# Quarter-wise low parts of x on VectorE, two h turns moved in front of the second score tile, and three batches of roots at the end

**Trace summary.** How to read it: one execution, slowest core, us unless ns; L and a number is a source line. 1 busy time by engine, 2 the same in 40 slices (tenths; PEclk the granted TensorE clock), 3 DMA queues, 4 the chain that set the end, 5 groups by cost and what they waited for, 6 DMA issues and landing times.

```text
span 472.3 us, 7291 instructions
## 1 busy us (share of the span) xinstructions
PE 452.4 (96%) x2340; PEld 376.6 (80%) x2340; DVE 363.2 (77%) x525; ACT 239.4 (51%) x385; POOL 234.0 (50%) x229
## 2 busy tenths in 40 slices
PE   8899979999999999999999999999999999999990
PEld 7788867788887888878887888878887888888780
DVE  4885688768886798668886798758886798788977
ACT  6674354751469125861369225761369224765531
POOL 1231046241558418671458517671557616653576
PEclk9999999999999999999999999999999999999997
DMA  8999045613023350526014360526014260056013
GB/s 257 339 298 237 7 108 115 223 21 70 3 65 136 101 123 0 158 89 157 0 33 167 93 130 0 155 68 177 1 34 168 76 125 2 22 168 168 1 44 134
DMA packets 58268, 50.44 MB, mean 107 GB/s; under 512 B 23680, under 2 KB 40832, under 8 KB 58240
## 3 DMA queue, kind: packets, MB, share of 16 engines
q1 hardware_dynamic: 58240, 50.09, 37.9%
HBM read 28.58 MB, written 20.97 MB: 105 GB/s over the span
## 4 chain that ended last, share of the span: by engine, by line
PE 83%; DVE 7%; issue 3%; ACT 3%; DMA 1%; SPq 1%; POOL 0%; DVEq 0%; ACTq 0%; POOLq 0%
PE acc L408 29%; PE out_ps L408 28%; PE sc_ps L408 13%; PE pT_ps L529 4%; PE pT_ps L443 3%; PE acc L485 1%; PE acc L486 1%; DVE pT_s L1046 1%; DMA xf<-xT 1%; ACT pT_s L780 1%; PE pT_ps L408 1%; DVE xf L1195 1%; PE pT_ps L454 1%; PE pT_ps L616 1%; DVE hf L981 1%
## 5 line engine op out<-in xcount | busy, mean ns | idle before, releaser
L1310 POOL TENSOR_TENSOR s<-s,rden 128x1024 f32<-128x1024 f32 x28 | 58.1, 2077 | 129.2 <-DVE rden L1041 129.2
L408 PE MATMUL acc<-x_s,w_s 128*128 128x512 f32 x384 | 96.9, 400 | 0.0
L408 PE MATMUL out_ps<-wo_s,act_s 128*128 128x512 f32 x360 | 91.3, 399 | 0.5 <-DVE act_s L975 0.4
L408 PEld LDWEIGHTS acc<-x_s,w_s 128*128 128x128 f32 x384 | 71.1, 190 | 15.5
L408 PEld LDWEIGHTS out_ps<-wo_s,act_s 128*128 128x128 f32 x360 | 65.6, 188 | 14.5 <-issue 0.6
L774 ACT ACTIVATE s<-s 128x1024 f32<-128x1024 f32 x28 | 29.7, 1062 | 77.2 <-DVE s L1030 77.2
L408 PEld LDWEIGHTS sc_ps<-k_bd,q_s 128*128 128x128 f32 x360 | 46.9, 190 | 5.8 <-DVE s L1030 3.0
L408 PE MATMUL sc_ps<-k_bd,q_s 128*128 128x256 f32 x360 | 48.2, 283 | 2.6 <-DVE s L1030 2.6
L408 PE MATMUL out_ps<-act_s,wq_s 128*128 128x512 f32 x192 | 48.2, 399 | 0.3 <-DVE act_s L985 0.3
L408 PE MATMUL acc<-act_s,wq_s 128*128 128x512 f32 x192 | 47.9, 399 | 0.0
L1333 POOL TENSOR_TENSOR r<-r,bcast 128x512 f32<-128x512 f32 x28 | 36.5, 1304 | 21.8 <-ACT r L796 20.8
(11 more groups left out here) (166 smaller groups left out, 742.6 us busy)
## 6 DMA issues: line engine op xcount, KB each, us to landing
h_scr<-h_turn SPq DMA_DIRECT2D x32, 256.0 KB, 4.4
r<-h_scr SPq DMA_DIRECT2D x28, 256.0 KB, 2.7
out<-r SPq DMA_DIRECT2D x28, 256.0 KB, 2.0
xf<-xT SPq DMA_DIRECT2D x6, 1024.0 KB, 5.6
xf<-xT SPq DMA_DIRECT2D x8, 256.0 KB, 5.1
cw_b<-cw_scr SPq DMA_DIRECT2D x6, 256.0 KB, 4.0
hf<-w SPq DMA_DIRECT2D x4, 256.0 KB, 4.5
h_turn<-wkT SPq DMA_DIRECT2D x4, 256.0 KB, 6.4
```

The lines of the kernel that those rows point to most:

```text
L408: mm = pe.matmul(out_ap, stat(a, k), mov(b, k), start=first and k == ks[0] and j == 0, stop=last and k == ks[-1] and j == 2)
L1310: pool.tensor_tensor(p, p, rden[:, t, :].unsqueeze(2).to_broadcast((P, HEADS, KEYS)), ALU.mult).then_inc(p_norm, PART)
```

**Starting point.**

| what | value |
|---|---|
| time, median of 3 (lowest to highest) | 475.38 us (474.43 to 476.31) |
| the profiled execution: its time / its span | 474.13 us / 472.3 us |
| granted TensorE clock, mean | 0.989 |
| PE busy | 452.4 us, 96% of the span |
| DVE busy | 363.2 us, 77% |
| ACT busy | 239.4 us, 51% |
| POOL busy | 234.0 us, 50% |
| chain that ended last | PE 83%, DVE 7%, issue 3%, ACT 3%, DMA 1% |

**Task.**

```python
def layer0(ctx, x, W, b):
    ti = softmax(x @ ctx.T) @ ctx                 # 64 keys
    return tanh(concat([x, ti]) @ W + b) + x      # W is 1024 x 512
def layer1(h, ctx, Wq, bq, Wk, bk, Wv, bv, Wo, bo, gamma, beta):
    Q, K, V = heads(h @ Wq.T + bq), heads(ctx @ Wk.T + bk), heads(ctx @ Wv.T + bv)
    a = softmax(Q @ K.T / sqrt(32)) @ V           # 16 heads of 32
    y = h + merge(a) @ Wo.T + bo
    return (y - mean(y)) * rsqrt(var(y) + 1e-5) * gamma + beta
```

**Change tried.** ScalarE's, VectorE's, TensorE's and GpSimd's programs change in the setup, and ScalarE's and GpSimd's in `finish`. VectorE takes all four low parts of block 0's x (GpSimd took two of them), TensorE waits for them quarter by quarter, and the split of the first quarter of wk goes in front of the first context product's. Two of block 0's four `h_bias` and `turn` move in front of the scores' first tile; the other two turns move behind `shifted(first, 0, 1)`. In `finish` the roots of tiles 2 to 5 are taken in two batches, each with a semaphore.

```diff
@@ TensorE, layer0_scores
-                pe.wait_ge(x_hi, st.at(d, PER_BLOCK))
-                pe.wait_ge(x_lo, st.at(d, PER_BLOCK))
                 for k in ks:
+                    pe.wait_ge(x_hi, st.at(d, PART * (k + 1)))
+                    pe.wait_ge(x_lo, st.at(d, PART * (k + 1)))
@@ ScalarE, finish
                     if n < 2:
                         act.wait_ge(root6_step, ROOT_STEPS)
+                    elif n < 4:
+                        act.wait_ge(root6b_step, ROOT_STEPS)
...
-                for c in range(CHUNKS):
+                for c in range(2):
                     attended7_hi(1, c)
-                for n in (2, 3, TILES):
+                normalise_tail(2)
+                for c in range(2, CHUNKS):
+                    attended7_hi(1, c)
+                for n in (3, TILES):
                     normalise_tail(n)
@@ ScalarE, setup
             x_split(first, 0, range(CHUNKS))
+            split_hi("wk", (0,))
             context_hi(0, cw_out[:, HI, 0, :], sc_ps[:, 0:D])
-            split_hi("wk", (0,))
             context_hi(1, cw_out[:, HI, 1, :], sc_ps[:, D:2 * D])
...
+            h_bias(first, 0, 0)
+            h_bias(first, 0, 1)
             scores0(first, 1)
+            h_bias(first, 0, 2)
+            h_bias(first, 0, 3)
             probs_exp(first, 0, 0)
             probs0_exp(first, 1)
             context_hi(K_PARTS + 1, v_out[:, HI, 1, :], out_ps[0])
             probs0_T(first, 1)
-            for c in range(CHUNKS):
-                h_bias(first, 0, c)
@@ VectorE, setup
-            x_split(first, 0, (2, 3))
+            x_split(first, 0, range(CHUNKS))
+            split_lo("wk", (0,))
             context_lo(0, cw_out[:, :, 0, :], sc_ps[:, 0:D])
-            split_lo("wk", (0,))
...
+            turn(first, 0, 0)
+            turn(first, 0, 1)
             shifted(first, 0, 0)
             probs0(first, 1)
             context_lo(K_PARTS + 1, v_out[:, :, 1, :], out_ps[0])
             sums(first, 0, 0)
-            for c in range(CHUNKS):
-                turn(first, 0, c)
             shifted(first, 0, 1)
+            turn(first, 0, 2)
+            turn(first, 0, 3)
@@ GpSimd, finish
                 affine(st, 0, 0)
+                pool.wait_ge(ln_stats, st.at(0, PER_BLOCK))
+                roots(2, 4, root6b_step)
                 affine(st, 0, 1)
-                pool.wait_ge(ln_stats, st.at(0, PER_BLOCK))
                 pool.wait_ge(stats7_step, 4)
-                roots(2, 6, root7_step)
+                roots(4, 6, root7_step)
                 affine(st, 0, 2)
@@ GpSimd, setup
-            x_split(first, 0, (0, 1))
```

More of the change, by code:

```diff
@@ L216, in build @@
         root_step, consts_made = sem("root_step"), sem("consts_made")
-        centred7_done, root6_step, root7_step = sem("centred7_done"), sem("root6_step"), sem("root7_step")
+        centred7_done, root6_step, root6b_step, root7_step = (sem(n) for n in ("centred7_done", "root6_step", "root6b_step", "root7_step"))
         ROOT_STEPS = 9
```

**Outcome.** Run time went down by 1.5%.

The changed kernel takes 467.86 us (median of 6 runs, 467.43 to 468.42) against 474.91 us (6 runs beside it) before: a ratio of 0.9846, 95% interval 0.9828 to 0.9865, 7.05 us less. The forecast of 472.2 us lies 4.3 us above the measured time, and the low end of its range, 470.6 us, still 2.7 us above it.

A forecast was written before the change was run, and what follows sets the result against it. The prediction took TensorE to bound the kernel nearly everywhere (PE busy 96% of the span), so savings count only where it waits: 475.38 - 2.8 - 0.3 - 0.1 = 472.2 us, range 470.6 to 474.4 us.

The forecast's parts named there:

- The missed term: Layer 0's scores: TensorE's earlier start counted in the setup only, worth no more than wk's earlier low parts; nothing for later blocks.
- The mis-sized term: Setup's end, moved biases and turns: TensorE gains 2.6 us, VectorE's chain up to 3.1 us less late turns; counted 2.8 us.
- the two late turns: Two turns behind the second shift in the setup; their time was to be subtracted from VectorE's gain of up to 3.1 us.
- The 3.1 us: VectorE in the setup: the second maximum can start at about 62.4 us instead of 65.51 us, 3.1 us earlier.
- TensorE's floor: Third tile of scores: TensorE cannot start before its own queue is through at 65.43 us, so it gains 2.6 us.
- The setup: Kernel start: VectorE through wk's low parts about 0.4 us sooner; counted 0.3 us, some of which may be absorbed.
- The end: In `finish`: VectorE's closing chain stays as it was; only GpSimd's affines gain, 0.1 us in the sum.
- GpSimd's affines: Kernel end: they move up by half a microsecond, worth 0.2 us at most, 0.1 us in the sum.
- The roots: Kernel end: the joint batch's roots are there at 458.76 us, well before VectorE's final chain takes them.
- The way it might have gone wrong: Early biases and turns delay layer 0's copy and first maximum about 1 us each, among other delays: 476.5 us; slower 0.06.

**Why the prediction was wrong.**

**Outcome and cause.** The change made the kernel 7.05 us faster (467.86 us, 0.9846 of before), where 3.2 us had been forecast. Two causes carry it. Moving block 0's biases and turns out of the way of the second score tile gives 3.9 to 4.4 us: put back in the changed kernel they cost 3.9 us, and made alone in the kernel before they gain 4.4 us. The wait of TensorE for the low parts of x quarter by quarter gives 1.6 to 1.9 us, in the blocks behind the first two: taken back there it costs 1.6 us, made alone it gains 1.9 us. The setup's low parts of x are worth less than a microsecond and are not clear of noise: with them shared again between VectorE and GpSimd the median rose by 0.4 us, and the ranges overlap. The finish was not run alone; by the traces it gives some 0.25 us. The leads of the changed kernel in the two traces add up to the 6.7 us by which the span shrank: 0.72 us at the first tile of scores, 4.62 - 0.72 = 3.90 us more at block 2, 6.45 - 4.62 = 1.83 us more at block 7, and 0.25 us behind that.

**The missed term: a shared helper.** The prediction counted the quarter-wise wait only in the setup, as part of the earlier start of layer 0's scores, and put it at nothing for the rest of the kernel. TensorE's program had been described as changing in the setup. But the diff changes `layer0_scores`, and every block calls it. In a later block GpSimd takes the four low parts in one row, and before the change TensorE waited for the end of the fourth. These rows are the kernel before, in the middle of the run:

```profile
149.25 5.06 POOL L1300 TENSOR_TENSOR x_s<-xf,x_s 128x512 fp32r<-128x512 f32 x4 [2.12 <-ACT x_s L743]
...
154.54 1.68 PEld L443 LDWEIGHTS pT_ps<-x_s,ctx_b 128*128 128x128 f32 x8 [0.51 <-issue]
154.55 2.10 PE L443 MATMUL pT_ps<-x_s,ctx_b 128*128 128x512 f32 x8
```

The low parts end at 149.25 + 5.06 = 154.31 us, and the loads start right behind, after 0.51 us of idle time that no name is given to ("issue"). After the change they start as soon as TensorE is through with the work before them, since three quarters are there already and the fourth is due only for the last matmuls:

```profile
144.63 5.05 POOL L1309 TENSOR_TENSOR x_s<-xf,x_s 128x512 fp32r<-128x512 f32 x4 [1.81 <-ACT x_s L743]
...
149.45 1.77 PEld L443 LDWEIGHTS pT_ps<-x_s,ctx_b 128*128 128x128 f32 x8
149.67 1.98 PE L443 MATMUL pT_ps<-x_s,ctx_b 128*128 128x512 f32 x8
```

The scores' loads end at 151.22 us, and GpSimd's last part was there at 149.68 us. From block to block the kernel now takes 53.14 to 53.22 us, before it was 53.47 to 53.61 us. Block 2's loads had no idle time before them in either kernel, so the gain is that of blocks 3 to 7, 0.26 to 0.47 us each. So little hardly shows in a page where PE is busy for 96% of the span; over the five blocks it is 1.83 us.

**The mis-sized term: which engine paces the stretch behind the wait.** For the move of the biases and turns the prediction counted 2.8 us; by itself it measured 3.9 to 4.4 us. It put TensorE's gain at the 2.6 us that TensorE stood idle ahead of the third tile of scores, VectorE's chain at up to 3.1 us less what the two late turns take, and settled between the two. The 3.1 us were well read: with this move made alone the second maximum began at 62.33 us, where 62.4 us had been counted. The cuts from it were wrong. TensorE's floor, its own queue, held for this one tile, but the work behind it isn't paced by TensorE. It is paced by a chain on VectorE and ScalarE: second maximum (the largest score of each row of the second tile), shift (its subtraction), sums, third maximum, shift, addition of x to h, and only then the copy by ScalarE and the low part by VectorE of the first tile's transposed probabilities, for which the second tile's transposes wait. Its head moved by 65.51 - 61.62 = 3.89 us, of which 0.72 us had been there before, so 3.17 us is its own. The two late turns take nothing from this: they lie where VectorE had waited 1.19 us for ScalarE's exponentials. The first row is the sums in the kernel before, the second the sums after, right behind the turns' end at 65.26 us and 3.61 us behind the second maximum, where it was 3.63 us before:

```profile
69.14 1.22 DVE L1039 TENSOR_REDUCE den<-s 128x16 f32<-128x1024 f32 x1 [1.19 <-ACT s L774]
...
65.23 1.22 DVE L1046 TENSOR_REDUCE den<-s 128x16 f32<-128x1024 f32 x1
```

The chain gained 0.69 us more on its way, in one operation. Before, the addition stood beside GpSimd's last split of wo:

```profile
72.68 1.29 POOL L1340 TENSOR_TENSOR wo_s<-r,wo_s 128x512 fp32r<-128x512 f32 x1
...
72.90 1.61 DVE L981 TENSOR_TENSOR hf<-hf,xf 128x512 f32<-128x512 f32 x1
```

After, it came ahead of it, and it was GpSimd that took longer:

```profile
68.99 0.92 DVE L988 TENSOR_TENSOR hf<-hf,xf 128x512 f32<-128x512 f32 x1
...
69.33 1.74 POOL L1349 TENSOR_TENSOR wo_s<-r,wo_s 128x512 fp32r<-128x512 f32 x1
```

1.61 - 0.92 = 0.69 us, and 3.17 + 0.69 = 3.86 us; with the biases and turns moved alone the lead at the second tile's transposes was 3.87 us, at block 2 3.86 us. This 0.69 us is luck for the change: nothing in the prediction asked which of the two operations comes first. The Trainium skill, SBUF — State Buffer, section "Who interferes with whom", says that a VectorE instruction with two inputs in SBUF contends with a GpSimd instruction that reads SBUF; both operations here are of that kind, and these rows agree. So do the other three traces with the turns in the old place: the addition began 0.23 to 0.70 us behind GpSimd's split, took 1.61 to 1.14 us, and ended 1.84 or 1.85 us behind the split's start each time (1.83 us in the kernel before).

**What the clock did not do.** TensorE's granted clock fell to 0.50 (1.2 GHz) behind the 2.58 us wait before the change and stays at 1.00 (2.4 GHz) after it, and it is tempting to book the stretched matmuls, 0.8 us in each of two groups, as gain. With 20 transposes that nobody needs filling the wait in the kernel before, these matmuls ran at full clock, TensorE waited 2.33 us for VectorE instead of 0.74 us, and from the second maximum to the second tile's transposes it took 12.09 us against 12.10 us: nothing. The whole kernel took 475.16 us against 474.82 us. The filling only put the half clock off, to 78 to 81 us, where it cost 0.74 us by the traces (24.21 us from the second tile's transposes to block 2's layer 0 scores, against 23.47 us). The changed kernel has it in neither place.

**The setup.** Here 0.3 us had been counted, from wk's low parts 0.4 us earlier, and TensorE's earlier start on layer 0's scores at no more, since its next products would wait for those parts. In the kernel before they didn't wait: TensorE stood idle for 1.77 us until the last low part of x was there (12.77 + 1.32 = 14.09 us), and then ran from the scores into wk's products at 16.11 us without a pause.

```profile
14.18 2.08 PE L443 MATMUL acc<-x_s,ctx_b 128*128 128x512 f32 x8 [1.77 <-issue]
```

After the change the scores start at 12.56 us with no wait, and wk's products at 14.39 us, with one wait of 0.22 us. wk's low parts came 17.69 - 16.27 = 1.42 us earlier: part of it is that four undisturbed subtractions at 0.69 us end long before a shared set does (1.32 us for the last one), part is that ScalarE came to x 0.56 us sooner in that execution (9.15 us against 9.71 us), by operations ahead of it that wait for loads and that the change doesn't touch. Two other kernels with the same start of the setup began layer 0's scores at 12.92 and 13.09 us, not at 12.56 us. Half of the lead is then given back, as the last quarter of block 1's x is split at 48.67 us in the changed kernel and was at 48.68 us before; ScalarE's split of the third queries stands behind it at 49.20 us in both. 0.72 us is left at the first tile of scores, and not all of it need be the change's: over all traces that tile began at 51.33 to 52.10 us with the new start of the setup and at 51.82 to 52.51 us with the old one. With this part undone in the changed kernel it took 468.27 us, 0.4 us more with ranges that overlap, and the span grew by 0.9 us. So the 0.3 us may be right or up to half a microsecond short.

**The end.** The prediction allowed 0.1 us, from GpSimd's affines, and left VectorE's chain that ends the kernel as it was. The roots weren't early for everyone: ScalarE waited 2.58 us for those of the joint batch. GpSimd's affines did come 0.44 us sooner against VectorE's chain, but the gain lies in that chain itself, in one operation. The first row is before, the second after:

```profile
460.69 0.98 DVE L1204 SCALAR_TENSOR_TENSOR xf<-xf,rstd,bcast 128x512 f32<-128x512 f32 x1
...
454.15 0.75 DVE L1211 SCALAR_TENSOR_TENSOR xf<-xf,rstd,bcast 128x512 f32<-128x512 f32 x1
```

Before, it began while GpSimd was in one of its affines (459.81 to 461.12 us); after, it began behind the end of one and 0.11 us ahead of the next, which took 1.77 us instead of 1.52 us. It took 0.75 us in all four traces with the new finish and 0.98 to 1.25 us in all four with the old one, and from block 7's scores to the end of the span the kernels with the new finish took 103.15 to 103.33 us, those with the old one 103.49 to 103.75 us. The finish was not changed by itself in any run. The size came near by luck, by another path than the one counted.

**The way it might have gone wrong** was that early biases and turns hold back layer 0's copy and the first maximum. The copy did come later behind its scores, 0.64 us after their end where it had been 0.1 us, but TensorE took it up no later (1.53 us behind the start of the first tile of scores, before 1.52 us). The first maximum followed that start by 1.73 us, before by 1.72 us; the two early turns end at 52.63 us, and it starts at 53.20 us.

**What to carry to other kernels.**

When a diff touches a helper, list its callers before counting: here a wait that cost 0.3 to 0.4 us in each of five blocks was worth more than one of 1.77 us in the setup. Price a wait not by the idle time of the engine that shows it, but by how far the chain behind it moves, and follow that chain until the bottleneck engine waits for nothing again. An accumulation over k needs its operands one part at a time, so let it wait for them one part at a time. Before filling a wait to save the clock, look whether TensorE paces what follows, and where the next wait is: the fall may only move there.

**What the runs showed of the hardware.**

Full clock on TensorE was worth nothing where another chain paced the stretch: 12 matmuls of a projection behind the second shift took 3.82 us with the clock at 0.50 for their first part and 3.04 us at 1.00, and the stretch around them took 12.10 and 12.09 us. Where no such chain stood behind it, the same fall cost 0.74 us. The clock fell to 0.50 behind waits of 2.58 us (kernel before, and the changed one with the turns put back) and of 2.33 us (with the filled wait), and did not fall behind the 1.28 us that TensorE waits at 73 us in the changed kernel, nor behind the 1.77 us ahead of 14.18 us in the kernel before. Which of two neighbouring operations of VectorE and GpSimd came first by a fraction of a microsecond decided which of them took longer: the addition on VectorE 1.61 instead of 0.92 us, or the subtraction on GpSimd 1.74 instead of 1.29 us.
